# Layer 0's first chunk: four bound pieces and four projections ahead of the first scores, the rest inside the first two chunks

## The edit

Ahead of the first scores stay the four pieces of chunk 0's 512 queries and four projections (`BEGIN = 4`: both halves of `q` chunk 0, both halves of `k` chunk 0). The other six, with the four that the first two segments held before, are spread over the eight half-steps of these two segments (`beginning`). The pieces of chunks 1 and 2 are loaded into `x_rows` and `res`, two buffers, and worked on in chunk 0, one in each segment after the first clip. Chunk 3's are cut into eight halves and worked on in chunk 1. The loads of `x_rows` for chunks 0 and 1 come after the buffers are free.

```diff
...
             60: ("k", 1, 1), 61: ("v", 1), 62: ("k", 2, 0), 63: ("k", 2, 1)}
     assert not set(uses) & set(NEXT)
     order = sorted([*uses, *NEXT])
+    BEGIN = 4
     PRJ = len(order)
     SECOND = [n for n in order if n % 2]
     FIRST = len(NEXT)
...
         if n in uses:
             return b, uses[n]
         return (following(b), NEXT[n]) if more and n in NEXT else None
+    def beginning(b, k, part):
+        left = [(NEXT[n], u) for u, n in enumerate(NEXT) if u >= BEGIN]
+        left += [(uses[n], use_number(b, n, True)) for n in range(SJ * LAG)]
+        slots = (1, 1, 1, 1, 1, 1, 2, 2)
+        at = sum(slots[:4 * k + part])
+        return left[at:at + slots[4 * k + part]]
     def run(engine, prologue, chunk, tail):
         prologue()
...
         s_w = sem("weights_loaded")
         s_bo = sem("bo_with_bv")
         s_adj = [sem(f"adj_loaded{i}") for i in range(4)]
+        s_late = [sem(f"adj_loaded_late{i}") for i in range(2)]
         s_flag = sem("adj_flagged")
         s_ones = sem("ones_set")
         s_xT = sem("x_cols_loaded")
...
             return slice(QUAD * h, QUAD * h + QUAD)
         stage = probs[:, :, :, :].rearrange("p s h i -> p s (h i)").bitcast(I32)
+        late_stage = [t[:, :, :, :].rearrange("p s t f -> p s (t f)").bitcast(I32) for t in (x_rows, res)]
         adj_v = adjT.rearrange("(q a p) (c i) -> c q p a i", p=P, a=4, i=CW)
         block = ctx.enter_context(nc.Block())
...
                 sp.dma_start(w[:, :, :], d.rearrange("(k p) o -> p k o", p=P)).then_inc(s_w, 16)
             sp.dma_start(x_cols[:, :, :], xT[0].rearrange("(k p) n -> p k n", p=P)).then_inc(s_xT, 16)
-            for i in range(NC * 4):
-                if i >= 4:
-                    sp.wait_ge(s_flag, 2 * (i - 3))
-                sp.dma_start(stage[:, i % 4, :].rearrange("p (a i) -> p a i", a=4),
-                             adj_v[i // 4, i % 4]).then_inc(s_adj[i % 4], 16)
+            for i in range(4):
+                sp.dma_start(stage[:, i, :].rearrange("p (a i) -> p a i", a=4), adj_v[0, i]).then_inc(s_adj[i], 16)
+            def load_late_piece(i):
+                if i >= 2:
+                    sp.wait_ge(s_flag, 2 * (4 + i - 1))
+                sp.dma_start(late_stage[i % 2].rearrange("p s (a i) -> p (s a) i", i=CW), adj_v[1 + i // 4, i % 4])\
+                  .then_inc(s_late[i % 2], 16)
+            def load_last_piece(i):
+                if i < 2:
+                    sp.wait_ge(s_flag, 2 * 12)
+                else:
+                    sp.wait_ge(s_flag, 2 * (12 + i - 1))
+                sp.dma_start(late_stage[i % 2][:, 1, :].rearrange("p (a i) -> p a i", i=CW),
+                             adj_v[NC - 1, i // 2][:, 2 * (i % 2):2 * (i % 2) + 2, :]).then_inc(s_late[i % 2], 16)
             def load_rows(b, c):
                 sp.wait_ge(s_xfree, count(b, NC, c + 1))
...
                     sp.wait_ge(s_prj, use_number(b, LAST_Q, more) + 1)
                     sp.dma_start(x_cols[:, :, :], batch_of(xT, following(b))
                                  .rearrange("(k p) n -> p k n", p=P)).then_inc(s_xT, 16)
-                load_rows(b, c)
+                if prev == 0:
+                    for i in range(8):
+                        load_late_piece(i)
+                if prev == 1:
+                    sp.wait_ge(s_flag, 2 * 12)
+                    load_rows(b, 0)
+                    for i in range(8):
+                        load_last_piece(i)
+                    sp.wait_ge(s_flag, 2 * 20)
+                    load_rows(b, 1)
+                if prev == 2:
+                    load_rows(b, c)
                 if prev == 2:
                     store_x1(*back(b, c - 2, NC))
...
             def prologue():
                 for u, n in enumerate(NEXT):
-                    take((0, 0), NEXT[n], u)
+                    if u < BEGIN:
+                        take((0, 0), NEXT[n], u)
             def exponential(b, n, p):
                 pair = slice(2 * p, 2 * p + 2)
...
                     n = c * JB + SJ * k
                     first = use_at(b, n, more)
                     second = use_at(b, n + 1, more)
+                    if not prev and k < LAG:
+                        for part in range(4):
+                            for use, number in beginning(b, k, part):
+                                take(b, use, number)
+                            exponential(b, n + part // 2, part % 2)
+                        continue
                     exponential(b, n, 0)
                     if prev and k in (6, 7):
                         norm(*back(b, c - 1, NC), 2 * (k - 6), 0)
...
                 last.then_inc(s_bo, 1)
                 pe.wait_ge(s_xT, 16)
                 for u, n in enumerate(NEXT):
-                    project(None, NEXT[n], u)
+                    if u < BEGIN:
+                        project(None, NEXT[n], u)
                 pe.wait_ge(s_bo, HALVES + 2)
             def chunk(b, c, prev, more):
...
                                 pe.sem_inc(s_prj, TO)
                             first = None
                     if not prev and k < LAG:
-                        for i in (n, n + 1):
-                            for p in range(PAIRS):
-                                scores(b, i, p)
-                            if i == n and first:
-                                project(*first, use_number(b, n, more))
+                        for part in range(4):
+                            scores(b, n + part // 2, part % 2)
+                            for use, number in beginning(b, k, part):
+                                if number >= FIRST and (number - FIRST) % 2:
+                                    pe.sem_inc(s_part2, 1)
+                                project(b, use, number)
+                        continue
                     elif first and second:
                         pair_with_two(b, n, at, q, *first, use_number(b, n, more),
                                       *second, use_number(b, n + 1, more), second_number(b, n + 1, more))
...
                                   piece.rearrange("p (a i) -> p a i", a=4), -LIM, None, ALU.add)\
                    .then_inc(s_flag, 1)
+            def late_piece(i):
+                q, c = i % 4, 1 + i // 4
+                dve.wait_ge(s_late[i % 2], 16 * (i // 2 + 1))
+                piece = late_stage[i % 2]
+                dve.tensor_scalar(piece, piece, 0, int(2 * LIM), ALU.not_equal, ALU.mult).then_inc(s_flag, 1)
+                dve.wait_ge(s_flag, 2 * (4 + i) + 1)
+                dve.tensor_scalar(clip_hi[:, 4 * q:4 * q + 4, c * CW:(c + 1) * CW],
+                                  piece.rearrange("p s (a i) -> p (s a) i", i=CW), -LIM, None, ALU.add)\
+                   .then_inc(s_flag, 1)
+            def last_piece(i):
+                dve.wait_ge(s_late[i % 2], 16 * (4 + i // 2 + 1))
+                piece = late_stage[i % 2][:, 1, :]
+                dve.tensor_scalar(piece, piece, 0, int(2 * LIM), ALU.not_equal, ALU.mult).then_inc(s_flag, 1)
+                dve.wait_ge(s_flag, 2 * (12 + i) + 1)
+                dve.tensor_scalar(clip_hi[:, 2 * i:2 * i + 2, (NC - 1) * CW:NC * CW],
+                                  piece.rearrange("p (a i) -> p a i", i=CW), -LIM, None, ALU.add)\
+                   .then_inc(s_flag, 1)
             def prologue():
                 dve.wait_ge(s_w, 160)
                 bias_with_bv()
-                for i in range(NC * 4):
+                for i in range(4):
                     clip_piece(i)
-                dve.wait_ge(s_flag, 2 * NC * 4)
+                dve.wait_ge(s_flag, 2 * 4)
             def clip(b, n, p):
                 c, j = divmod(n, JB)
...
                 before = back(b, c - 1, NC)
                 for k in range(CSEGS):
                     n = c * JB + SJ * k
+                    if prev == 1 and k == 0:
+                        dve.wait_ge(s_flag, 2 * 12)
                     clip(b, n, 0)
+                    if prev == 0:
+                        late_piece(k)
+                    if prev == 1:
+                        last_piece(k)
                     if prev == 2 and k == 0:
                         times_gamma(*back(b, c - 2, NC), 1)
                     if prev == 2 and k == 1:
...
                     if prev or k >= LAG:
                         normalise(*back(b, n // SJ - LAG, SEGS))
                     clip(b, n + 1, 1)
+                if prev == 1:
+                    dve.wait_ge(s_flag, 2 * 20)
             def tail(b):
                 c = NC - 1
```

## The computation

```python
scores = jnp.einsum('bhnd,bhjcd->bhnjc', q, kc) / jnp.sqrt(jnp.asarray(Dh, dtype=q.dtype))
scores = jnp.clip(scores, -10.0, 10.0)
mask = adj_matrix.reshape(N, Nc, CHUNK)[None, None]
scores = jnp.where(mask == 0, jnp.asarray(-10.0, scores.dtype), scores)
attn = jax.nn.softmax(scores, axis=-1)
ctx = jnp.einsum('bhnjc,bhjcd->bhnd', attn, vc)
```

## The kernel as it stood

| what | value |
|---|---|
| time, median of 3 runs | 3761.14 us (3759.18 to 3761.43) |
| profiled execution: time / span | 3766.52 us / 3764.7 us |
| mean granted TensorE clock | 0.983 of full |
| busy share of the span: PE, DVE, ACT, POOL | 94%, 82%, 68%, 57% |
| first slice of 40 (94 us): PE, DVE, ACT, POOL busy, in tenths | 5, 6, 2, 1 |
| slice 2: PE, DVE, ACT, POOL | 9, 7, 6, 7 |

### One profiled run, no edit

How to read it: one execution, slowest core, us unless ns; L and a number is a source line. 1 busy time by engine, 2 the same in 40 slices (tenths; PEclk the granted TensorE clock), 3 DMA queues, 4 the chain that set the end, 5 groups by cost and what they waited for, 6 DMA issues and landing times. The chain is left out here.

```text
span 3764.7 us, 136320 instructions
## 1 busy us (share of the span) xinstructions
PE 3554.9 (94%) x57302; PEld 2472.4 (66%) x57302; DVE 3096.7 (82%) x3575; ACT 2547.5 (68%) x3746; POOL 2129.9 (57%) x1088
## 2 busy tenths in 40 slices
PE   5999999999999999999999999997499999999997
PEld 2656655655675575566567556553478888888886
DVE  6787788688688778868877886897599999999996
ACT  2666666666666666656666666664478889898897
POOL 1786778687677767767877776786012111112220
PEclk9999999999999999999999999998699999999999
DMA  6010010001001000100100100000212122222211
GB/s 228 3 36 14 20 37 14 17 17 42 14 14 37 20 14 16 41 14 14 42 14 14 42 14 14 20 19 19 73 47 67 58 70 67 69 68 68 57 34 57
DMA packets 128582, 145.63 MB, mean 39 GB/s; under 512 B 29776, under 2 KB 113616, under 8 KB 125904
## 3 DMA queue, kind: packets, MB, share of 16 engines
q1 hardware_dynamic: 126704, 136.14, 11.3%
q10 hardware_dynamic: 1248, 0.40, 0.1%
HBM read 102.70 MB, written 33.75 MB: 36 GB/s over the span
## 5 line engine op out<-in xcount | busy, mean ns | idle before, releaser
L275 POOL TENSOR_TENSOR psums<-probs 128x1024 f32<-128x1024 f32 x512 | 1288.4, 2517 | 631.8 <-ACT probs L378 630.2
L378 ACT ACTIVATE probs<-probs 128x1024 f32<-128x1024 f32 x1024 | 1083.7, 1058 | 818.3 <-DVE probs L854 796.9
L490 PE MATMUL ctx_ps<-probs,v_rows 64*32 64x512 f32 x16256 | 1479.5, 590 | 11.7 <-DVE seg_ctx L777 10.4
L854 DVE SCALAR_TENSOR_TENSOR probs<-sc_ps,edges 128x1024 f32<-128x1024 f32 x1024 | 1225.4, 1217 | 217.2 <-PE sc_ps L477 205.9
L477 PE MATMUL sc_ps<-q_cols,k_cols 64*32 64x512 f32 x16384 | 1207.0, 592 | 48.3 <-DVE probs L854 44.9
L1413 PE MATMUL out_ps<-wh,e 128*128 128x257 f32 x4096 | 926.0, 382 | 51.8 <-DVE e L1540 51.0
L1413 PEld LDWEIGHTS out_ps<-wh,e 128*128 128x128 f32 x4096 | 772.4, 190 | 170.9 <-issue 39.1
L490 PEld LDWEIGHTS ctx_ps<-probs,v_rows 64*32 64x32 f32 x16256 | 660.7, 106 | 291.8 <-issue 189.8
L477 PEld LDWEIGHTS sc_ps<-q_cols,k_cols 64*32 64x32 f32 x16384 | 531.0, 106 | 341.5 <-issue 217.2
L484 PE MATMUL den_ps<-psums,ones 64*32 64x512 f32 x4064 | 599.6, 594 | 18.0 <-DVE seg_ctx L777 11.2
L286 POOL TENSOR_TENSOR ctx_t<-ctx_t,seg_ctx 128x1024 f32<-128x1024 f32 x224 | 535.7, 2392 | 49.5 <-DVE seg_ctx L777 49.4
(11 more groups left out here) (96 smaller groups left out, 3216.4 us busy)
## 6 DMA issues: line engine op xcount, KB each, us to landing
x_cols<-in_xT SPq DMA_DIRECT2D x8, 2048.0 KB, 7.9
probs<-in_adjT SPq DMA_DIRECT2D x16, 1024.0 KB, 8.3
x_rows<-in_x SPq DMA_DIRECT2D x32, 512.0 KB, 4.1
x<-res SPq DMA_DIRECT2D x32, 512.0 KB, 2.9
x_in<-x SPq DMA_DIRECT2D x32, 512.0 KB, 4.8
x_res<-x SPq DMA_DIRECT2D x32, 512.0 KB, 5.8
out<-h SPq DMA_DIRECT2D x32, 512.0 KB, 3.3
high<-rows SPq DMA_DIRECT2D x16, 512.0 KB, 4.2
```

What stands on the lines that cost most here:

```text
L275: pool.tensor_tensor(psums[:, q % 2, pair, :], probs[:, (SJ * q) % RING, pair, :], probs[:, (SJ * q + 1) % RING, pair, :], ALU.add).then_i ...
L378: act.activation(probs[:, n % RING, pair, :], probs[:, n % RING, pair, :], ACT.Exp, scale=DH ** -0.5).then_inc(s_exp, 1)
L490: return pe.matmul(ctx_ps[quad(h), z, :], v_rows[head_rows(r), n % JB, at:at + QUAD], probs[head_rows(r), n % RING, h, :], start=start, st ...
L854: dve.scalar_tensor_tensor(out=probs[:, n % RING, pair, :], in0=sc_ps[:, p, :, :], scalar=-LIM, in1=clip_hi[:, j, c * CW:(c + 1) * CW][:, ...
```

## Measured

New time over old: 1.0073, so slower.

The changed kernel took 3789.65 us (median of 6 runs, 3784.92 to 3791.33), against 3761.01 us for the kernel before (3758.93 to 3762.54 in 6 runs): a ratio of 1.0073, 95% interval 1.0063 to 1.0083. It is 28.6 us slower. The profiled execution took 3784.92 us, with a span of 3783.1 us.

What follows compares the result with a forecast made beforehand. The prediction took PE to bound the kernel once chunk 0 is under way, but not at the start. It summed 3761.1 - 16 (start) + 4 (late pieces) = 3749 us, 8 times in 10 between 3743 and 3757.

Steps and rivals of the forecast that it cites:

- The start: Up to the third segment: scores start near 31 us, not 46.66; third segment near 61, not 77.20; gain 16 us.
- The work of the pieces under PE: Chunks 0 and 1: DVE's twelve late pieces mostly fit under PE's work, charged 4 us for both chunks.
- The price of a piece: DVE in chunks 0 and 1: a piece is two operations of 1.23 us, 2.46 us together.
- The other side: Chunks 0 and 1: DVE and POOL so full that the pieces' 29.5 us come up whole, about 3775 us; slower: 0.05.
- The loads: Two staging buffers and later row loads: they have most of a segment's time, so charged nothing.

## Afterwards

### Why the prediction was wrong

The main cause of the measured time: the two DVE operations on each piece that the change moved into chunks 0 and 1 and POOL's additions exclude each other, so that inside the chunks an operation of 1.22 us lasts up to 3.46. Every DVE operation behind them is late, and PE waits for the clips. With the pieces' work kept on DVE in a form that runs beside POOL (one operation a piece, which also writes out a sum and makes bounds of 0 and 80 in place of -80 and 80), the kernel took 3746.59 us instead of 3789.65; with two operations of 32 elements in the pieces' place, and the pieces' work on ScalarE, it took 3759.81 instead of 3748.22.

- **The start: right.** Scores were to begin near 31 us and the third segment near 61, a gain of 16. They began at 31.84 and 60.45, a gain of 16.75.
- **The work of the pieces under PE: near in size, when it is only work.** 4 us were charged for both chunks. In the form that runs beside POOL the work cost 2.8 us (a lead on the kernel before of 16.4 us at the first clip of the third segment, of 13.6 at that of chunk 2's third), and that kernel's 3746.59 us lies beside the forecast of 3749. The sums of DVE's work were a little low: chunk 0 lasts 72.55 us by its first clips (62.36 to 134.91), so 19.7 us of pieces are 11.4 in 42, not 10, and chunk 1's 9.8 are 5.7, not under 5.
- **The price of a piece: the step that failed.** The prediction took a piece as two operations of 1.23 us, and with it 37 us of DVE work in a stretch of 42. The 1.23 was read at the start, where POOL does nothing (busy for 0.00 us from 31 to 62.4). Beside POOL the two took 3.46 + 3.25 = 6.7 us. The late operations of both chunks were recorded as busy for 74.4 us in all; without waiting they would be about 30 (16 at 1.22 and 16 on half pieces at 0.68, the shortest that one of those took), so about 44 us were waiting. The loss from the third segment to chunk 2 was 41.9 us, where 4 had been charged. That the two sizes are near each other does not make the waiting a price of one for one: two operations of 32 elements in each segment waited as long in all, without the pieces' work and with POOL not held up, and that kernel lost 21.4 us over the same segments.
- **The other side was seen and priced wrongly.** DVE and POOL were called so full that the pieces might come up in the chunks. That let the pieces' 29.5 us come up whole, for 3775 us. The measured time lies 15 us beyond even that, because the prediction took the work for the price and left out the waiting: the work alone cost 2.8 us where it did not exclude POOL.
- **The loads: right.** No charge was made for the staging buffers and the later row loads; the run with ScalarE in DVE's place kept them and took 3748.22 us.

Why nothing gave way: the waiting fell into step. In the late part of chunk 0 each segment had DVE's late operations for 6.7 us, two clips for 2.3, a wait of 1.9 for ScalarE, the scaling for 1.2 and two clips for 2.3, which is 14.4 us, as long as such a segment lasted (14.3 us from first clip to first clip). The clips that came late held the exponentials back, and these POOL's additions, which then began just when DVE came to the next piece:

```profile
128.50 3.45 DVE L892 TENSOR_SCALAR res<-res 128x2048 int32<-128x2048 int32 x1
...
128.49 2.37 POOL L324 TENSOR_TENSOR ctx_t<-ctx_t,seg_ctx 128x1024 f32<-128x1024 f32 x1
```

PE waited at the other end (it was busy for 33.35 us of the 42 from 88 to 130 us) and could not make up for it.

Could the trace of before have told? In part. In chunk 1 DVE adds `beta_r` to `x_rows` there, 128x512 elements and both inputs in SBUF. This is the source view of that line over the whole run, and its first operation beside POOL's:

```profile
L791 DVE TENSOR_TENSOR x_rows<-x_rows,beta_r x64: 672/1514/2914, 185.3 to 2619.2; 128x512 f32<-128x512 f32 x64
...
185.31 2.88 DVE L791 TENSOR_TENSOR x_rows<-x_rows,beta_r 128x512 f32<-128x512 f32 x1
...
185.27 2.36 POOL L275 TENSOR_TENSOR psums<-probs 128x1024 f32<-128x1024 f32 x1
```

It lasts between 0.67 and 2.91 us, with no wait in front of it, and the one shown ends at 188.19, 0.56 us after POOL's addition at 187.63: it waited inside itself. That the pieces' operations, with one input, would wait too, no row of before shows, as POOL was idle when they ran. The rule stands in the Trainium skill, SBUF — State Buffer, section Who interferes with whom: a DVE operation in a two-port mode and a GpSimd operation on SBUF do not share their ports, one blocks until the other's whole instruction is done, and `tensor_scalar` can enter such a mode, but not the form that writes out its accumulator. This case's traces agree: 3.46 us beside POOL for 1.22 alone, and 2.28 us in every whole piece for the form with the accumulator.

Single executions drift apart by some us later on without a cause that these traces show (3784.92 to 3791.33 for the changed kernel). At the first clip of chunk 2's third segment the changed kernel, the form that runs beside POOL and the pieces on ScalarE stand +25.1, -13.6 and -14.0 us from the kernel before; the medians stand +28.6, -12.9 and -11.2. For the short operations the two are +5.2 and +0.4, so their price is 19 us by the first and 11.6 by the second, against the pieces on ScalarE without them.

### What to carry to other kernels

An operation's price is to be read where it will run: a DVE time taken while POOL is idle is no price for a stage where POOL is busy. Before DVE work is moved into such a stage, look at the shortest and the longest time of its kind there; where they differ by the length of a POOL operation, move it to ScalarE or into a form that keeps its length, even one that is slower alone. And a busy share does not tell work from waiting: from 88 to 130 us DVE at 36.03 us of 42 looked full of work, but the pieces' operations in that stretch were recorded for some 19 us (1.70 of the first, then 3.25 + 2.48 + 3.29 + 3.44 + 3.27, and 1.50 of the last), for at most 8.5 us of work (seven at 1.22).

### What was not expected of the hardware

The wait goes by instruction and not by data: an operation on 32 elements waited about as long as one on 2048 (2.29 us at the median for 0.17 alone, and 3.46 for 1.22). And one operation of 2.28 us on 2048 elements in the place of two of 1.22, with bounds of 0 and 80, made the kernel 43 us faster (3746.59 for 3789.65 us): it is nearly twice as long as one of them, but it ran beside POOL, whose additions in chunk 0 kept their 2.36 to 2.40 us.
